# Recommender tower, one core: the rows of four small tables picked by TensorE in place of gathers

## The chip, the core and the metric

The kernel runs as one program on one core of a Trainium2 chip. The metric is the time of one execution on the device in microseconds (us). Three timed runs of the kernel before gave 606.38, 607.58 and 608.22 us, median 607.58. One more execution was profiled: it took 607.01 us, of which 605.2 us lie between its first and its last instruction (the span); the other 1.8 us lie outside the span.

## The reference

A batch of 2048 samples has 27 categorical features. For each, a row of 128 numbers is looked up in that feature's table; all 351 products between pairs of the 27 rows are taken; rows, pairs and 16 dense numbers go through three layers. Everything is float32.

```python
e = jnp.stack([tbl_f[ids[:, f]] for f in range(27)], axis=1)    # (2048, 27, 128)
inter = jnp.einsum('bfd,bgd->bfg', e, e)[:, I, J]               # pairs I < J: 351 numbers
h = jnp.concatenate([e.reshape(2048, -1), inter, dense_ctx], 1) # 3456 + 351 + 16 = 3823
h = jnp.maximum(h @ W_top1 + b_top1, 0.0)                       # 3823 -> 512
h = jnp.maximum(h @ W_top2 + b_top2, 0.0)                       # 512 -> 256
y = h @ W_top3                                                  # 256 -> 1
```

Tables 23 to 26, the last four, have 1000 rows each (512 KB); the others have from 1000 to 125000 rows.

## The kernel before, in words

The batch is cut in 16 tiles of 128 samples. The weights of the first layer stay on the chip for the whole run. Every engine has its own list of instructions, written out by hand in the order in which it runs; engines wait for each other by semaphores only. The lists are Python loops: the program has no scheduler.

**Gathers (GpSimd, shown as POOL, L193).** For each tile and feature one indirect DMA fetches 128 rows, one per sample, into `emb`: 27 a tile, 432 in all. `emb` holds one tile. The features are taken in groups of four (the last group of three), and the gathers of a group for the next tile wait until TensorE has turned that group of this tile.

**Turning and splitting.** TensorE (PE) transposes each gathered 128x128 block into one of two PSUM banks (`turn_group`, L206). ScalarE (ACT, L335) rounds the group to the reduced-precision format fp32r, the high part; VectorE (DVE, L404) subtracts it from the original, which gives the low part (both are `split_group`). Both parts are written into `emb_x`, where the features of one sample lie side by side. A split of the next tile may start only when all gram products of this tile are done, because it overwrites what they read.

**First layer (PE, L219 to L221).** Each feature takes three fp32r products of 128x512: high part by high weights, high by low, low by high. The products with the 368 other columns (pairs, dense numbers and the bias) come a tile later as three plain float32 products (`multiply_columns`, L265).

**Gram units (PE, L244).** The pair products of a tile are made in 16 units of two matmuls with 224 columns, each unit in one PSUM bank; three banks take turns. ScalarE copies the even units out (L367) and VectorE the odd ones (L414), four copies a unit. `BEFORE_UNIT` says how many features' first-layer products stand ahead of each unit.

**The tile after.** VectorE turns the copied blocks (`turn_blocks`, L420), adds the parts (L426), packs the pairs (L440) and does the last layer (L449, L452). PE transposes the columns (L257), and then the hidden values (`turn_h1`, L272), and makes the second layer (`layer_2`, L279) right behind the last gram unit of the next tile.

So a tile's work on PE is, in order: four groups of features with the next groups' transposes and the last tile's columns in between, then the 16 gram units with the other eleven features and the first two groups of the next tile between them, then the second layer of the last tile.

Of the kernel before, what the change touches and what calls it, by code (L numbers as in the profile page):

```python
# [5 lines left out]
def dlrm_tower_kernel(nc, dense_ctx, ids, tables, w_top1, b_top1, w_top2, b_top2, w_top3, out):  # L6
# [17 lines left out]

    GF = 4
    GROUPS = [list(range(f, min(f + GF, NF))) for f in range(0, NF, GF)]
    NG = len(GROUPS)
    COL_CHUNKS = [(c, min(P, NCOL - c)) for c in range(0, NCOL, P)]
# [15 lines left out]
    BANKS = 3  # L44

    ctx = ExitStack()
    with ctx:
# [11 lines left out]
        w_hi = sb("w_hi", [P, NF, H1], fp32r)  # L59
        w_lo = sb("w_lo", [P, NF, H1], fp32r)  # L60
# [10 lines left out]
        h1 = sb("h1", [P, H1])  # L71
        h1_t = sb("h1_t", [P, H1])
# [10 lines left out]

        stage = g_buf[:, 0:STAGES * H1].rearrange("p (s n) -> p s n", s=STAGES)
# [4 lines left out]
        ps_late = ps("ps_late", [P, 512])  # L89

# [5 lines left out]
        s_gather = [sem(f"s_gather{g}") for g in range(NG)]  # L96
# [33 lines left out]
        def turned_bank(n, g):  # L130
            return ps_t[:, n % 2, 0:GF * P].rearrange("p (b f) -> p b f", f=GF)[:, :, 0:len(GROUPS[g])]

# [16 lines left out]
        def _(sp):  # L149
# [10 lines left out]
            for c in range(NF):  # L160
                load_weights(c)

# [10 lines left out]
            for j in range(NJ):  # L173
                sp.dma_start(ctx_rows[j * Q:(j + 1) * Q, :, :].rearrange("p t c -> p (t c)"),
                             rows[j, :, :]).then_inc(s_ctx, 16)
            sp.wait_ge(s_y, TILES)
# [5 lines left out]
        def _(pool):  # L182
# [3 lines left out]
                               base=0, pattern=[[-1, P]], channel_multiplier=1).then_inc(s_ident, 1)  # L186
            pool.wait_ge(s_ids, 16)
            for t in range(TILES):
                for g in range(NG):
                    if t > 0:  # L190
                        pool.wait_ge(s_pe_t, NG * (t - 1) + g + 1)
                    for f in GROUPS[g]:
# [6 lines left out]
        def _(pe):  # L199
            def turn_group(t, g):  # L200
                n = NG * t + g
                pe.wait_ge(s_gather[g], (t + 1) * 16 * len(GROUPS[g]))
                if n >= 2:
                    pe.wait_ge(s_emb_lo, n - 1)
                for i, f in enumerate(GROUPS[g]):
                    last = pe.transpose(turned_bank(n, g)[:, :, i], emb[:, f * D:(f + 1) * D],  # L206
                                        ident[:, :])
                last.then_inc(s_pe_t, 1)

            def multiply(t, f):  # L210
# [3 lines left out]
                if f == GROUPS[g][0]:  # L214
                    pe.wait_ge(s_emb_lo, NG * t + g + 1)
# [44 lines left out]
            def multiply_columns(t):  # L260
                pe.wait_ge(s_cols_out, t + 1)
                if t == 0:
                    pe.wait_ge(s_w_late, 64)
# [20 lines left out]
            BEFORE_UNIT = [2, 1, 1, 0, 1, 1, 0, 1, 1, 0, 1, 1, 0, 1, 0, 0]  # L284
            assert len(BEFORE_UNIT) == UNITS and sum(BEFORE_UNIT) == NF - 4 * GF

            pe.wait_ge(s_ident, 1)
            turn_group(0, 0)
            turn_group(0, 1)
            for t in range(TILES):  # L290
                multiply_group(t, 0)
                turn_group(t, 2)
                multiply_group(t, 1)
                turn_group(t, 3)
                multiply_group(t, 2)
                if t > 0:
                    turn_columns(t - 1)
                turn_group(t, 4)
                if t > 0:
                    multiply_columns(t - 1)  # L300
                multiply_group(t, 3)
                turn_group(t, 5)
                if t > 0:
                    turn_h1(t - 1)
                turn_group(t, 6)
                f = 4 * GF
                for k in range(UNITS):
                    for _ in range(BEFORE_UNIT[k]):
                        multiply(t, f)
                        f += 1  # L310
# [12 lines left out]
        def _(act):  # L323
# [5 lines left out]
            def split_group(t, g):  # L329
                n = NG * t + g  # L330
                act.wait_ge(s_pe_t, n + 1)
                if t > 0:
                    act.wait_ge(s_emb_mm, n - NG + 1)
# [174 lines left out]
```

## Time and profile before

| | |
|---|---|
| median of three timed runs | 607.58 us |
| the profiled execution, and its span | 607.01 us, 605.2 us |
| PE busy | 539.0 us (89% of the span), 2576 matmul instructions |
| PE loading weights, beside that | 481.3 us |
| VectorE busy | 349.6 us (58%) |
| ScalarE busy | 233.7 us (39%) |
| GpSimd busy, its gathers | 416.7 us (69%) |
| memory read | 37.28 MB, 62 GB/s over the span |

A row of a timeline gives start and duration in us; "idle before" in brackets is how long the engine had nothing to do ahead of that instruction, and who ended it. Matmuls are pipelined: one that is "0.40" long is followed by the next after 0.24, so the work on PE is read from the distance between starts, and a float32 product appears as two instructions. "DVE" is VectorE, "ACT" ScalarE, "POOL" GpSimd, "PEld" the loading of weights for a matmul.

### The profile page before, as it was taken

Reading aid. Unit: us, or ns where it says so; the run is one execution under the profiler, and the core shown is the slowest. Engines: PE = TensorE matmul, PEld = TensorE weight load, DVE = VectorE, ACT = ScalarE, POOL = GpSimd, SP = SyncE. Lnnn points to the kernel's source line nnn. Section 1 sums busy time; section 2 is a strip of 40 time slices with the busy share of each in tenths; the row PEclk is TensorE's granted clock in tenths of the full one; section 3 lists DMA queues with packets and bytes.
Section 4 is the critical chain, followed back from the end, with each engine's and each line's share of the span. In section 5 each row is a group of like instructions: output and inputs, shape, how many; then the busy total and the mean of one; then the engine's idle time right before and its main releaser. Section 6 shows DMA issues by size and latency. Waiting matters only on the chain.

```text
span 605.2 us, 7902 instructions
## 1 busy us (share of the span) xinstructions
PE 539.0 (89%) x2576; PEld 481.3 (80%) x2576; DVE 349.6 (58%) x1165; ACT 233.7 (39%) x716; POOL 416.7 (69%) x438
## 2 busy tenths in 40 slices
PE   0758899999989999998999999999999999899965
PEld 0648788888988888897988888898888889798852
DVE  2653828366583837457482746648383755738381
ACT  2644244261524335162433426152433516243341
POOL 5777777777777777777777777777777777774000
PEclk9977899999999999999999999999999999999997
DMA  7682111111111111111111111111111111111000
GB/s 231 223 243 77 53 55 53 50 57 53 53 48 56 50 54 53 53 53 52 54 51 53 54 48 53 52 54 53 53 53 52 53 53 53 52 54 35 1 0 2
DMA packets 19436, 37.82 MB, mean 62 GB/s; under 512 B 7636, under 2 KB 8660, under 8 KB 19396
## 3 DMA queue, kind: packets, MB, share of 16 engines
q0 software_dynamic: 13824, 28.34, 16.1%
q1 hardware_dynamic: 5284, 8.72, 4.3%
q10 hardware_dynamic: 288, 0.26, 0.2%
q8 instruction: 21, 0.34, 0.2%
q14 instruction: 19, 0.16, 0.1%
HBM read 37.28 MB, written 0.01 MB: 62 GB/s over the span
## 4 chain that ended last, share of the span: by engine, by line
PE 71%; DVE 17%; POOL 4%; issue 4%; DMA 2%; ACT 1%; DVEq 0%
PE ps_acc L219 18%; PE ps_acc L220 14%; PE ps_acc L221 14%; DVE g_buf L420 9%; PE ps_gram L244 9%; PE ps_acc L265 8%; DVE g_buf L414 6%; PE ps_t L206 5%; POOL emb L193 4%; DVE emb_x L404 2%; PE ps_late L272 1%; DMA emb<-in_tbl,idx 1%; PE ps_late L257 1%; DMA idx<-in_ids 1%; ACT cols_t L343 1%
## 5 line engine op out<-in xcount | busy, mean ns | idle before, releaser
L193 POOL DMA_INDIRECT emb<-in_tbl,idx x432 | 416.0, 963 | 136.1 <-issue 129.5
L219 PE MATMUL ps_acc<-w_hi,emb_x 128*128 128x512 f32 x432 | 211.5, 490 | 22.9 <-DVE emb_x L404 22.9
L414 DVE COPY g_buf<-ps_gram 32x112 f32<-32x112 f32 x512 | 138.4, 270 | 85.7 <-PE ps_gram L244 75.1
L220 PE MATMUL ps_acc<-w_lo,emb_x 128*128 128x512 f32 x432 | 174.6, 404 | 0.0
L221 PE MATMUL ps_acc<-w_hi,emb_x 128*128 128x512 f32 x432 | 173.4, 401 | 0.0
L367 ACT ACTIVATE g_buf<-ps_gram 32x112 f32<-32x112 f32 x512 | 130.9, 256 | 86.9 <-PE ps_gram L244 82.4
L404 DVE TENSOR_TENSOR emb_x<-ps_t,emb_x 128x512 fp32r<-128x512 f32 (+1 forms) x112 | 74.6, 666 | 149.6 <-ACT emb_x L335 149.1
L219 PEld LDWEIGHTS ps_acc<-w_hi,emb_x 128*128 128x128 f32 x432 | 130.5, 302 | 35.9 <-issue 22.8
L220 PEld LDWEIGHTS ps_acc<-w_lo,emb_x 128*128 128x128 f32 x432 | 135.2, 313 | 2.6
L335 ACT ACTIVATE emb_x<-ps_t 128x512 fp32r<-128x512 f32 (+1 forms) x112 | 63.8, 583 | 180.6 <-PE ps_t L206 180.3
L221 PEld LDWEIGHTS ps_acc<-w_hi,emb_x 128*128 128x128 f32 x432 | 131.9, 305 | 1.1
L206 PE MATMUL ps_t<-ident,emb 128*128 128x128 f32 x432 | 67.4, 278 | 27.7 <-DMA emb<-in_tbl,idx 27.7
L244 PEld LDWEIGHTS ps_gram<-emb_x 128*128 128x128 f32 x512 | 82.2, 190 | 9.6 <-DVE emb_x L404 3.0
L244 PE MATMUL ps_gram<-emb_x 128*128 128x224 f32 x512 | 87.8, 278 | 0.0
L206 PEld LDWEIGHTS ps_t<-ident,emb 128*128 128x128 f32 x432 | 52.0, 143 | 33.0 <-issue 15.1
L420 DVE STREAM_TRANSPOSE g_buf<-g_buf 128x1792 f32<-128x1792 f32 x16 | 58.0, 3628 | 0.1
L265 PE MATMUL ps_acc<-w_cols,cols_t 128*128 128x512 f32 (+1 forms) x96 | 47.5, 632 | 3.7 <-ACT cols_t L343 3.7
L440 DVE TENSOR_TENSOR cols<-gram,g_buf 128x26 f32<-128x26 f32 (+25 forms) x416 | 39.7, 173 | 0.0
L265 PEld LDWEIGHTS ps_acc<-w_cols,cols_t 128*128 128x128 f32 (+1 forms) x96 | 17.7, 198 | 24.1 <-issue 16.4
L279 PE MATMUL ps_late<-w,h_t 128*128 128x256 f32 x128 | 30.4, 380 | 0.7 <-ACT h_t L356 0.7
L279 PEld LDWEIGHTS ps_late<-w,h_t 128*128 128x128 f32 x128 | 23.1, 190 | 3.4 <-ACT h_t L356 0.9
L350 ACT ACTIVATE h<-ps_acc 128x512 f32<-128x512 f32 x16 | 9.6, 598 | 41.6 <-PE ps_acc L265 41.6
(23 smaller groups left out, 120.0 us busy)
## 6 DMA issues: line engine op xcount, KB each, us to landing
g_buf<-in_W_top SPq DMA_DIRECT2D x27, 256.0 KB, 4.2
emb<-in_tbl,idx POOLq DMA_INDIRECT x432, 2.5
w_cols<-in_W_top SPq DMA_DIRECT2D x1, 512.0 KB
w<-in_W_top SPq DMA_DIRECT2D x1, 512.0 KB
w_cols<-in_W_top SPq DMA_DIRECT2D x1, 222.0 KB
idx<-in_ids SPq DMA_DIRECT2D x1, 216.0 KB, 5.2
b_rows<-in_b_top ACTq DMA_DIRECT2D x1, 128.0 KB, 4.4
w_rows<-in_W_top ACTq DMA_DIRECT2D x1, 128.0 KB, 5.6
```

The costliest lines, as they stand in the source:

```text
L193: pool.indirect_dma_start(out=emb[:, f * D:(f + 1) * D], out_offset=None, in_=tables[f], in_offset=bass.IndirectOffsetOnAxis(ap=idx[:, t, ...
L206: last = pe.transpose(turned_bank(n, g)[:, :, i], emb[:, f * D:(f + 1) * D], ident[:, :])
L219: pe.matmul(acc, emb_part(0, f), w_hi[:, f, :], start=(f == 0), stop=False)
L220: pe.matmul(acc, emb_part(0, f), w_lo[:, f, :], start=False, stop=False)
L221: last = pe.matmul(acc, emb_part(1, f), w_hi[:, f, :], start=False, stop=False)
L244: last = pe.matmul(ps_gram[:, n % BANKS, i * NJ * XW:(i + 1) * NJ * XW], gram_weights(q), gram_stream(q), start=True, stop=True)
L265: last = pe.matmul(ps_acc[:, t % 2, :], cols_t[0:k, n * P:(n + 1) * P], w_cols[0:k, n, :], start=False, stop=(n == NCC - 1))
L335: act.activation(group_part(0, g), turned_bank(n, g), ACT.Copy).then_inc(s_emb_hi, 1)
L367: last = act.activation(target, source, ACT.Copy)
L404: dve.tensor_tensor(group_part(1, g), turned_bank(n, g), group_part(0, g).bitcast(fp32), ALU.subtract).then_inc(s_emb_lo, 1)
L414: last = dve.tensor_copy(target, source)
L420: dve.transpose(g_turned.rearrange("p n f -> p (n f)"), g_raw.rearrange("p q n -> p n q")).then_inc(s_turned, 1)
```

## The change

The rows of features 23 to 26 are no longer gathered, except those of the first tiles. In each tile from 1 to 14 one of the four tables is loaded whole (125 partitions, each with eight rows of 128 numbers) and split into a high and a low part. A chunk of 125 table rows is used as the weights of a matmul whose moving operand is a matrix with a one where a sample's id is the row of the chunk. Eight chunks by two parts are sixteen matmuls of up to 512 columns, that is, four tiles of samples; they add up in a PSUM bank, and the sum is already transposed. ScalarE copies it to `e_off`. So each of the four tables is picked from once in four tiles, for the four tiles to come. In tiles 0 to 4 the features not yet picked (4, 4, 3, 2 and 1 of them: 14) are still gathered.

The ones are made by VectorE: it compares the ids, which a DMA has spread over the 125 partitions, with the row numbers of a chunk (`mark_ids`). The four features' first layer takes one plain float32 product each (`multiply_off`) in place of three of fp32r. The new sum needs a PSUM bank, so the gram units go through two banks in place of three. The second layer moves from behind unit 15 to behind unit 9, and the transposes of the hidden values from ahead of the units to behind unit 3. VectorE turns the blocks of the last tile after two splits, not after one.

```diff
-    BANKS = 3
+    BANKS = 2
...
+    PICKS = list(range(1, TILES - 1))
+    def picked(t):
+        return (t - 1) % NOFF
+    def pick_cols(t):
+        return 0 if t + NOFF < TILES else (t + 1) % NOFF * P
+    def gathered_off(t):
+        return list(range(NGAT + max(0, t - 1), NF)) if t <= NOFF else []
...
+            def load_table(b, t):
+                if b > 0:
+                    sp.wait_ge(s_tab_lo, b)
+                sp.dma_start(tab_raw[:, :], tables[NGAT + picked(t)].rearrange(
+                    "(p c) d -> p (c d)", c=NV)).then_inc(s_tab_raw, 16)
...
+            def pick(t, part):
+                b = t - PICKS[0]
+                lo = pick_cols(t)
+                for c in (2 * part, 2 * part + 1):
+                    pe.wait_ge(s_hot, NV * b + c + 1)
+                    if c == 0:
+                        pe.wait_ge(s_tab_lo, b + 1)
...
+                    pe.matmul(ps_pick[:, lo:], tab_hi[:, c * D:(c + 1) * D], ones[:, c % 2, lo:],
+                              start=(c == 0), stop=False)
+                    pe.matmul(ps_pick[:, lo:], tab_lo[:, c * D:(c + 1) * D], ones[:, c % 2, lo:],
+                              start=False, stop=(c == NV - 1)).then_inc(s_pick, 1)
+
+            def multiply_off(t, f):
+                j = f - NGAT
+                slot = t % NOFF * P
...
+                last = pe.matmul(ps_acc[:, t % 2, :], e_off[:, j, slot:slot + P], w_off[:, j, :],
+                                 start=False, stop=False)
...
             def gram_unit(t, k):
                 if k == 0:
-                    pe.wait_ge(s_emb_lo, NG * t + NG)
+                    pe.wait_ge(s_emb_lo, TURN[t, NG - 1] + 1)
+                    pe.wait_ge(s_off_lo, t + 1)
...
-            BEFORE_UNIT = [2, 1, 1, 0, 1, 1, 0, 1, 1, 0, 1, 1, 0, 1, 0, 0]
+            BEFORE_UNIT = [0, 1, 1, 1, 1, 1, 0, 1, 1, 0, 1, 1, 0, 1, 1, 0]
...
                 multiply_group(t, 1)
+                if t in PICKS:
+                    pick(t, 0)
                 turn_group(t, 3)
                 multiply_group(t, 2)
+                turn_group(t, 4)
+                multiply_group(t, 3)
                 if t > 0:
                     turn_columns(t - 1)
-                turn_group(t, 4)
+                turn_group(t, 5)
+                if t in PICKS:
+                    pick(t, 1)
+                if gathered_off(t):
+                    turn_group(t, NG)
                 if t > 0:
                     multiply_columns(t - 1)
...
                     gram_unit(t, k)
+                    if t > 0 and k == 3:
+                        turn_h1(t - 1)
+                    if t in PICKS and k in (4, 11):
+                        pick(t, 2 if k == 4 else 3)
+                    if t > 0 and k == 9:
+                        layer_2(t - 1)
                     if t + 1 < TILES and k in (8, 12):
                         turn_group(t + 1, (k - 8) // 4)
-                if t > 0:
-                    layer_2(t - 1)
...
+            def mark_ids(t, part):
+                b = t - PICKS[0]
+                lo = pick_cols(t)
+                if part == 0:
+                    dve.wait_ge(s_id_cols, ids_loaded(t))
+                for c in (2 * part, 2 * part + 1):
+                    if NV * b + c >= 2:
+                        dve.wait_ge(s_pick, NV * b + c - 1)
+                    dve.tensor_scalar(ones[:, c % 2, lo:], id_cols[:, lo:], row_no[:, c:c + 1],
+                                      None, ALU.is_equal).then_inc(s_hot, 1)
...
                     split_group(t, g)
-                    if t > 0:
-                        if g == 0:
+                    if g == 1:
+                        if t > 0:
                             turn_blocks(t - 1)
-                        if g == 1:
+                        if t in PICKS:
+                            split_table(t)
+                            mark_ids(t, 0)
```

PE at the end of a middle tile, before: `ps_gram` is a gram unit (two rows each; the last three units), `ps_late<-w,h_t` the second layer of the tile before, `ps_acc` a feature's first layer.

```order
L221 MATMUL ps_acc<-w_hi,emb_x 128x512
L244 MATMUL ps_gram<-emb_x 128x224 [waits s_act_raw]
L244 MATMUL ps_gram<-emb_x 128x224
L244 MATMUL ps_gram<-emb_x 128x224 [waits s_dve_raw]
L244 MATMUL ps_gram<-emb_x 128x224
L244 MATMUL ps_gram<-emb_x 128x224 [waits s_act_raw]
L244 MATMUL ps_gram<-emb_x 128x224
L279 MATMUL ps_late<-w,h_t 128x256 [waits s_h1_out]
L279 MATMUL ps_late<-w,h_t 128x256 x3
L219 MATMUL ps_acc<-w_hi,emb_x 128x512 [waits s_emb_lo,s_h1]
```

The same place after the change, from the transposes ahead of unit 13 to the first product of the next tile; `w_off,e_off` is a product of an off feature.

```order
L316 MATMUL ps_t<-ident,emb 128x128 [waits s_emb_lo,s_gather1]
L316 MATMUL ps_t<-ident,emb 128x128 x3
L347 MATMUL ps_acc<-w_off,e_off 128x512
L388 MATMUL ps_gram<-emb_x 128x224 [waits s_dve_raw]
L388 MATMUL ps_gram<-emb_x 128x224
L347 MATMUL ps_acc<-w_off,e_off 128x512
L388 MATMUL ps_gram<-emb_x 128x224 [waits s_act_raw]
L388 MATMUL ps_gram<-emb_x 128x224
L388 MATMUL ps_gram<-emb_x 128x224 [waits s_dve_raw]
L388 MATMUL ps_gram<-emb_x 128x224
L361 MATMUL ps_acc<-w_hi,emb_x 128x512 [waits s_emb_lo,s_h1]
```

The second layer no longer stands between the last unit and the next tile; units 13 and 14 each have a product of an off feature ahead of them.

VectorE at the start of a middle tile, before: `emb_x<-ps_t,emb_x` is a split, `g_buf<-g_buf` the turning of the last tile's blocks, `gram<-g_buf` the addition of its parts.

```order
L404 TENSOR_TENSOR emb_x<-ps_t,emb_x 128x128x4 [waits s_emb_hi]
L420 STREAM_TRANSPOSE g_buf<-g_buf 128x1792 [waits s_dve_raw,s_act_raw]
L404 TENSOR_TENSOR emb_x<-ps_t,emb_x 128x128x4 [waits s_emb_hi]
L426 TENSOR_TENSOR gram<-g_buf 128x729 [waits s_turned]
L436 COPY cols<-ctx_rows 128x16 [waits s_cols_t,s_sum]
```

After: `tab_lo` is the low part of the table, `ones` the marks of one chunk.

```order
L591 TENSOR_TENSOR emb_x<-ps_t,emb_x 128x128x4 [waits s_emb_hi] x2
L636 STREAM_TRANSPOSE g_buf<-g_buf 128x1792 [waits s_l2,s_dve_raw,s_act_raw]
L607 TENSOR_TENSOR tab_lo<-tab_raw,tab_hi 125x1024 [waits s_tab_hi]
L619 TENSOR_SCALAR ones<-id_cols,row_no 125x512 [waits s_pick,s_id_cols]
L619 TENSOR_SCALAR ones<-id_cols,row_no 125x512 [waits s_pick]
L591 TENSOR_TENSOR emb_x<-ps_t,emb_x 128x128x4 [waits s_emb_hi]
L642 TENSOR_TENSOR gram<-g_buf 128x729 [waits s_turned]
```

Two splits now run back to back, and four instructions stand ahead of the third.

## Rows read from the trace of the kernel before

**Rows 1.** Waits, whole span: engine, line, waited for; us in total, times, longest.
```profile
POOL emb L193 <- issue: 129.5, 425, 0.3
PE ps_t L206 <- DMA emb<-in_tbl,idx: 27.7, 5, 15.2
POOL emb L193 <- PE ps_t L206: 1.8, 6, 0.3
```

**Rows 2.** The stretch of one whole tile: length, busy us (count) by engine, clock, DMA.
```profile
core 0: us, PE busy (x) PEld busy (x) DVE busy (x) ACT busy (x) POOL busy (x), PEclk, DMA share, GB/s
308.72:343.36 34.64, 32.99 (x162) 29.75 (x162) 20.65 (x72) 13.57 (x43) 26.38 (x27) 1.00 0.17 52
```

**Rows 3.** Groups of instructions, whole span: busy us, mean ns; idle before.
```profile
L193 POOL DMA_INDIRECT emb<-in_tbl,idx x432 | 416.0, 963 | 136.1 <-issue 129.5 <-DMA idx<-in_ids 4.7 <-PE ps_t L206 1.8
L397 DVE TENSOR_TENSOR w_lo<-g_buf,w_hi 128x512 fp32r<-128x512 f32 x27 | 17.3, 692 | 5.7 <-ACT w_hi L326 5.7
L436 DVE COPY cols<-ctx_rows 128x16 f32<-128x16 f32 x16 | 2.8, 177 | 0.5
```

**Rows 4.** Timeline of PE: one feature, four transposes, the columns of a middle tile.
```profile
279.74 0.40 PE L219 MATMUL ps_acc<-w_hi,emb_x 128*128 128x512 f32 x1
...
280.45 0.40 PE L219 MATMUL ps_acc<-w_hi,emb_x 128*128 128x512 f32 x1
...
281.16 0.60 PE L206 MATMUL ps_t<-ident,emb 128*128 128x128 f32 x4
281.52 0.58 PE L219 MATMUL ps_acc<-w_hi,emb_x 128*128 128x512 f32 x1
...
285.70 2.85 PE L265 MATMUL ps_acc<-w_cols,cols_t 128*128 128x512 f32 x6 [0.20 <-ACT cols_t L343]
...
288.62 0.40 PE L220 MATMUL ps_acc<-w_lo,emb_x 128*128 128x512 f32 x1
```

**Rows 5.** Timeline of PE across the end of tile 7.
```profile
305.16 0.83 PE L244 MATMUL ps_gram<-emb_x 128*128 128x224 f32 x6
305.82 1.89 PE L279 MATMUL ps_late<-w,h_t 128*128 128x256 f32 x8
308.72 0.58 PE L219 MATMUL ps_acc<-w_hi,emb_x 128*128 128x512 f32 x1 [1.00 <-DVE emb_x L404]
...
312.74 0.61 PE L219 MATMUL ps_acc<-w_hi,emb_x 128*128 128x512 f32 x1 [0.45 <-DVE emb_x L404]
```

**Rows 6.** Timeline of VectorE over the same place.
```profile
305.57 2.27 DVE L414 COPY g_buf<-ps_gram 32x112 f32<-32x112 f32 x8 [0.56 <-PE ps_gram L244]
307.88 0.69 DVE L404 TENSOR_TENSOR emb_x<-ps_t,emb_x 128x512 fp32r<-128x512 f32 x1
308.49 3.62 DVE L420 STREAM_TRANSPOSE g_buf<-g_buf 128x1792 f32<-128x1792 f32 x1
312.03 0.66 DVE L404 TENSOR_TENSOR emb_x<-ps_t,emb_x 128x512 fp32r<-128x512 f32 x1
```

**Rows 7.** Timeline of PE, first tile: after short idle; last group; start of tile 1.
```profile
24.56 0.66 PE L206 MATMUL ps_t<-ident,emb 128*128 128x128 f32 x4 [1.86 <-DMA emb<-in_tbl,idx]
...
47.10 0.90 PE L206 MATMUL ps_t<-ident,emb 128*128 128x128 f32 x3 [4.96 <-DMA emb<-in_tbl,idx]
...
50.36 0.60 PE L244 MATMUL ps_gram<-emb_x 128*128 128x224 f32 x2
...
65.33 0.80 PE L219 MATMUL ps_acc<-w_hi,emb_x 128*128 128x512 f32 x1 [2.65 <-DVE emb_x L404]
65.92 0.63 PE L220 MATMUL ps_acc<-w_lo,emb_x 128*128 128x512 f32 x1
66.35 0.63 PE L221 MATMUL ps_acc<-w_hi,emb_x 128*128 128x512 f32 x1
```

**Rows 8.** The stretch behind the start of tile 1; columns as in Rows 2.
```profile
65.30:68.50 3.20, 3.17 (x8) 2.51 (x9) 3.20 (x1) 0.00 (x0) 2.59 (x3) 0.50 0.20 61
```

**Rows 9.** A DMA issue of SP: count, KB each, median us to landing.
```profile
g_buf<-in_W_top SPq DMA_DIRECT2D x27, 256.0 KB, 4.2
```

More of the change, by code:

```diff
@@ L25, in dlrm_tower_kernel, with members @@
     GF = 4
-    GROUPS = [list(range(f, min(f + GF, NF))) for f in range(0, NF, GF)]
+    NOFF = 4
+    NGAT = NF - NOFF
+    GROUPS = [list(range(f, min(f + GF, NGAT))) for f in range(0, NGAT, GF)]
     NG = len(GROUPS)
+    NV = 8
+    VP = tables[NGAT].shape[0] // NV
+    assert all(tables[f].shape[0] == NV * VP for f in range(NGAT, NF)) and VP <= P
+    PICKS = list(range(1, TILES - 1))
[5 more added lines that the diff above has]
+        return list(range(NGAT + max(0, t - 1), NF)) if t <= NOFF else []
+    TURNS = [(t, g) for t in range(TILES) for g in range(NG + (t <= NOFF))]
+    TURN = {tg: n for n, tg in enumerate(TURNS)}
+    def members(t, g):
+        return GROUPS[g] if g < NG else gathered_off(t)
     COL_CHUNKS = [(c, min(P, NCOL - c)) for c in range(0, NCOL, P)]
@@ L55, in sem @@
             return ctx.enter_context(nc.semaphore(name))
[L59 to L60 removed]
+        w_hi = sb("w_hi", [P, NGAT, H1], fp32r)
+        w_lo = sb("w_lo", [P, NGAT, H1], fp32r)
+        w_off = sb("w_off", [P, NOFF, H1])
         w_cols = sb("w_cols", [P, NCC, H1])
@@ L89, in dlrm_tower_kernel @@
         ps_late = ps("ps_late", [P, 512])
+        ps_pick = ps("ps_pick", [P, NOFF * P])
+        id_rows = nc.dram_tensor("id_rows", (NOFF * TILES, P), fp32, kind="Internal").ap()
         s_ids = sem("s_ids")
@@ L95, in dlrm_tower_kernel @@
         s_w_late = sem("s_w_late")
-        s_gather = [sem(f"s_gather{g}") for g in range(NG)]
+        s_gather = [sem(f"s_gather{g}") for g in range(NG + 1)]
+        s_row_int = sem("s_row_int")
+        s_row_no = sem("s_row_no")
+        s_id_f = sem("s_id_f")
+        s_id_t = sem("s_id_t")
+        s_id_out = sem("s_id_out")
+        s_id_rows = sem("s_id_rows")
+        s_id_cols = sem("s_id_cols")
+        s_tab_raw = sem("s_tab_raw")
+        s_tab_hi = sem("s_tab_hi")
+        s_tab_lo = sem("s_tab_lo")
+        s_hot = sem("s_hot")
+        s_pick = sem("s_pick")
+        s_e_off = sem("s_e_off")
+        s_off_hi = sem("s_off_hi")
+        s_off_lo = sem("s_off_lo")
+        s_off_mm = sem("s_off_mm")
         s_zero = sem("s_zero")
@@ L128, in group_part, with turned_bank, off_part, off_rows @@
             return emb_x[:, part, :, GROUPS[g][0]:GROUPS[g][-1] + 1]
-        def turned_bank(n, g):
-            return ps_t[:, n % 2, 0:GF * P].rearrange("p (b f) -> p b f", f=GF)[:, :, 0:len(GROUPS[g])]
+        def turned_bank(t, g):
+            bank = ps_t[:, TURN[t, g] % 2, 0:GF * P].rearrange("p (b f) -> p b f", f=GF)
+            return bank[:, :, 0:len(members(t, g))]
+        def off_part(part):
+            return emb_x[:, part, :, NGAT:NF]
+        def off_rows(t):
+            slot = t % NOFF * P
+            return e_off[:, :, slot:slot + P].rearrange("p f b -> p b f")
+        def id_runs(t):
+            last = min(t + NOFF, TILES - 1)
+            turn = min(last, t + NOFF - (t + 1) % NOFF)
+            return [(a, z) for a, z in ((t + 1, turn), (turn + 1, last)) if a <= z]
+        def ids_loaded(t):
+            return 16 * sum(len(id_runs(u)) for u in PICKS if u <= t)
+        def gathers_done(t, g):
+            return 16 * sum(len(members(u, g)) for u in range(t + 1))
         def gram_weights(q):
@@ L186, in _ @@
                                base=0, pattern=[[-1, P]], channel_multiplier=1).then_inc(s_ident, 1)
+            pool.iota(row_int[:, :], pattern=[[1, NV]], base=0, channel_multiplier=NV
+                      ).then_inc(s_row_int, 1)
             pool.wait_ge(s_ids, 16)
             for t in range(TILES):
-                for g in range(NG):
+                for g in range(NG + 1):
+                    if not members(t, g):
+                        continue
                     if t > 0:
-                        pool.wait_ge(s_pe_t, NG * (t - 1) + g + 1)
-                    for f in GROUPS[g]:
+                        pool.wait_ge(s_pe_t, TURN[t - 1, g] + 1)
+                    for f in members(t, g):
                         pool.indirect_dma_start(
```

174 lines of the change are left out of this document (139 added, 35 removed).

## The prediction

> **What bounds the kernel now.** I read the totals of the page first, then the waits, then one whole tile, then the timelines across one tile's end. Two engines look like the bound. POOL has 432 gathers of 963 ns with 129.5 us of issue between them [rows 1, 3], so (416.0 + 129.5) / 432 = 1.26 us each, 34.1 us for the 27 of a tile. A tile lasts 34.64 us [rows 2]. The reader is to see how close these two are, and then who waits for whom: POOL waits for PE only 1.8 us in all, but PE waits for gathers only 27.7 us in 5 places [rows 1], all of them in the first tile. After it no gather is ever late. PE has 32.99 us of work in the 34.64 us of a tile [rows 2]; the other 1.65 us are three waits: 1.00 at the start of a tile, 0.45 ahead of the second group, 0.20 ahead of the columns [rows 4, 5]. So PE's own list sets the pace, and POOL just keeps up. A gather taken away is worth nothing after tile 0; a matmul added costs its whole length.
>
> The wait at a tile's start is the one with a chain: the first split may come only after the last unit. Unit 15 starts at 305.16 + 2 x 0.22 = 305.60 (three units begin within 0.66 us), VectorE copies units 13 and 15 from 305.57 to 307.84, splits from 307.88, and PE goes on at 308.72 [rows 5, 6]. That is 3.12 us from unit 15 to the next tile, of which the second layer fills 1.89.
>
> **The change, for a middle tile (5 to 11).**
>
> Gathers: 4 fewer, 23 x 1.26 = 29 us of POOL in a tile, beside a PE list that gets longer. Worth 0.
>
> Picks: 16 matmuls of 512 columns. The pitch of such a matmul now is (280.45 - 279.74) / 3 = 0.236 us [rows 4]; 16 x 0.236 = **+3.78**. They lie on PE, where nothing hides them. Lower bound: a pass of a float32 product, 0.223 (next term), gives 3.57; upper bound: the pitch at the low clock, 0.43 [rows 7], 6.9. I take 0.236, the same kind of instruction.
>
> Off features: before, three fp32r products, 0.71. After, one float32 product. Three of these and one fp32r product go from 285.70 to 288.62 [rows 4], so (2.92 - 0.236) / 3 = 0.89 each, or 0.223 a pass. 4 x (0.89 - 0.71) = **+0.73**; between other units' short matmuls it could be 0.85 to 1.0, so +0.6 to +1.2. The Trainium skill (FP8 and Floating Point Precision, TensorE Precision Notes) says that true FP32 takes four passes through the array, which speaks against the swap of three products for one. By that rule, an estimate, an off feature would take 4/3 of 0.71, and the tile 0.2 us more than the row gives; the trace agrees with the direction, at 0.89 against 0.71.
>
> Transposes: four fewer, 281.52 - 281.16 = **-0.36** [rows 4].
>
> Two small waits go, the 0.45 and the 0.20: **-0.65**. The first goes since both splits now run ahead of the turning of the blocks. What is late next is the third split. From the end of the first split at 308.49 VectorE has: a split 0.60, the turning 3.55, the table's low part, two marks, a split. A subtraction of 512 elements takes 0.69, or 0.61 from its start to the next one's [rows 3, 6]. I take 0.65 for a mark, and for the table part with its 1024 elements 1.3. Marks are ready at 314.6 and 315.25, the split at 315.9. PE starts at 308.72, needs 2.97 for a group, 0.36 for transposes and 3.05 for the next: it wants the marks at 315.1 and 315.6 and, with 0.95 for the picks, the split at 316.4. It fits with 0.35 to 0.5 us to spare, so I take 0. Bounds: a mark costs between 0.18 (nothing but a fixed part, as the copies of 16 elements [rows 3]) and 1.3 (twice a split), the latter stalling PE by about 1.4. The Trainium skill (VectorE: DVE Perf Modes, Mode 2x_2P) says an fp32 op with a single tensor source in SBUF may run at two elements a cycle. By that rule a mark, an estimate, is half my value, the spare grows to over 1 us and the sum stays; no row here shows such an op, and it lowers only the chance of the stall.
>
> The tile's end: the second layer now stands in the unit phase, as work of its own: 1.89 less the overlap of matmul ends, 1.8. The chain without it: copy of unit 15 begins 0.41 after the unit's start (305.57 - 305.16), takes 1.12 (half of 2.27), the split and its way to PE 0.84 (308.72 - 307.88), 2.4 in all with the hand-over. Unit 13 is copied earlier here, because two off products now lie between it and unit 15. So 2.45 + 1.8 - 3.12 = **+1.13**. If ScalarE's copy of unit 14 is late, 0.3 more.
>
> Two banks: a unit may begin only when the copy of the one two back is done: 0.41 + 1.12 + 0.07 = 1.6 us from start to start. A unit is 0.22, a feature between units 0.82 with its switch. Two of each give 2.08: no wait. Where no feature stands between (units 6, 9, 12, 15) it is 1.26, but the second layer, picks or transposes lie in most of these places; unit 7 waits 0.34 and unit 15 0.2. **+0.55**, bounds 0 and 2.5 (every place with no feature waiting in full, marks ahead of a copy).
>
> Queued behind the wait of unit 0 for the off features' split are all units of the tile; that split (0.65) lies on VectorE ahead of the fourth group's, some 9 us before PE gets there. Tables and ids go over SP's queue, 512 KB and about 250 KB a tile; a table is asked for a tile ahead, and a transfer of 256 KB lands in 4.2 us [rows 9]. I count nothing.
>
> Sum: 3.78 + 0.73 - 0.36 - 0.65 + 1.13 + 0.55 = **+5.2 us a tile**, to 39.8.
>
> **The rest.** Tiles 1 to 11: 11 x 5.2 = 57.2. Tiles 1 to 4 turn 10 blocks that middle tiles do not, with four switches: +1.6. Tiles 12 to 14 pick for 3, 2 and 1 tiles of samples: 3 x 5.2 less 1.5 quarters of 3.78 (5.7), but short matmuls gain less than their columns, so less 4.2: +11.4. Tile 15 has no picks and no end: 0.73 - 0.36 - 0.65 + 1.8 + 0.55 = +2.1, and VectorE's tail starts 0.8 earlier. Tile 0: the last group lands at 47.10 as now; then transposes, a copy, two splits, so unit 0 begins at about 50.3, as it does now (50.36) [rows 7], but two features fewer are done. Behind it 32 gram matmuls and switches 5.0, 7 x 0.71, 4 x 0.89, two transposes 0.8, banks 0.55, low clock 1.6: unit 15 at 65.4 to 66.5, next tile at 68.3 against 65.33, less the 1.4 of low clock that is paid there now: +2.3 with the upper value. Together 57.2 + 1.6 + 11.4 + 2.1 - 0.8 + 2.3 = 73.8. The profiled execution took 607.01 with a span of 605.2; 607.01 + 73.8 = 680.8, and the median is 0.57 above it: 681.4. I say **681**.
>
> **Rivals.**
>
> *The clock falls at each tile's end.* At the end of tile 0 no second layer fills the gap: PE idles 2.65 us, and the next 3.2 us run at 0.50 of the clock, 1.2 GHz, with a pitch of 0.43 in place of 0.236 [rows 7, 8]. That costs 7.3 matmuls x 0.19 = 1.4 us. Later tiles idle 1.00 and keep 1.00 of the clock [rows 2]; after an idle of 1.86 four transposes took 0.66 together, where at the low clock three took 0.90 [rows 7]. After the change the idle is 2.45 less the last unit's 0.45, 2.0 us: nearer to the harmless row, but between. If the clock falls at all 15 ends: 681 + 21 = **702**. The Trainium skill (TensorE: Matmul & The Clock Gate, A second HAM failure mode) tells of a kernel that cycles through PSUM banks, idles briefly and often, and loses clock by it; the trace before, with three banks and such gaps, stays at 1.00.
>
> *Banks and VectorE stall more.* The upper bounds come half true, 1 us a tile: +14, **695**. For it: only 0.35 us to spare at the marks, and VectorE gets 6 us more work a tile. Against it: that makes 27 of 40.
>
> *PE's list is cheaper than it looks.* Picks at 0.223, no bank waits, the chain at the tile's end hidden better: 1.2 us a tile less, **664**.
>
> *The other side: gathers set the pace after all.* POOL's 34.1 is close enough to 34.64 that a hidden coupling could pace PE. Then four gathers fewer give up to 5 us a tile, and PE falls to its own work. It decides only if what is added to PE's list is under the 1.65 us of idle; picks would have to run at under 0.1 us each. Price: 15 x 1.65 = 25 less, **582**, or 600 with half of the idle kept.
>
> *The change does nothing:* only if what goes (the 1.65 us of idle, the transposes) just pays for picks that run in part beside other matmuls, **607**.
>
> **How the numbers follow.** Forecast 0.56 (669 to 692), clock 0.20 (693 to 715), stalls 0.13 (688 to 705), cheaper list 0.07 (655 to 668), the other side 0.03, nothing 0.01. The range leaves out the faster side, half of the cheap case and the upper half of the clock's: 665 to 706. A measurement of this kernel tells 0.3%, about 2 us, from no change: slower by more 0.96, faster 0.03, within it 0.01.
>
> **What would show it.** Tiles of 39 to 41 us at a clock of 1.00; PE busy at 590 us or more; picks with a pitch of 0.23 to 0.24; the wait for VectorE at a tile's first product at 2.0 us and none at the second; small waits for copies at units 7 and 15; POOL idle for 5 us or more a tile, waiting for PE's transposes. Stretches at half clock behind each tile's end would make the first rival right; waits ahead of the first pick or the third group the second; a tile under 34.6 us would make the whole reading wrong.

## The result and the profile after

The changed kernel takes 684.69 us (median of ten runs, 682.48 to 687.02) where the kernel before, on the same chip, takes 608.09 us. The ratio is 1.126, with a 95% interval of 1.1236 to 1.1284: slower by 76.6 us. The forecast was 681, in a range of 665 to 706. The profiled execution took 686.06 us with a span of 684.3.

The page of the changed kernel, totals and slices of the span (engine, busy us, share, instructions; one digit is a fortieth of the span, in tenths):

```profile
PE 604.2 (88%) x2687; PEld 502.1 (73%) x2687; DVE 415.6 (61%) x1295; ACT 260.1 (38%) x740; POOL 385.3 (56%) x389
...
PEclk9959999999999999999999999999999999999985
```

PE grew by 65 us of busy time, VectorE by 66, and POOL has 31 us less. Its waits, to be held against [rows 1]:

```profile
POOL emb L303 <- PE ps_t L316: 111.7, 37, 5.8
POOL emb L303 <- issue: 109.8, 344, 5.2
...
PE ps_acc L361 <- DVE emb_x L591: 30.3, 15, 2.0
...
PE ps_t L316 <- DMA emb<-in_tbl,idx: 18.8, 6, 8.5
...
PE ps_gram L388 <- DVE g_buf L628: 2.5, 15, 0.2
```

POOL waits for PE 111.7 us where it waited 1.8: the time that the gathers no longer take, and the 79 us by which the span grew, have become idle time of POOL. PE waits for the first split of a tile 15 times, 2.0 us each.

Two stretches of one whole tile each, then the first 4.3 us of each of them; the columns are length, busy us (count) by engine, granted clock, DMA share, GB/s:

```profile
core 0: us, PE busy (x) PEld busy (x) DVE busy (x) ACT busy (x) POOL busy (x), PEclk, DMA share, GB/s
312.21:350.94 38.73, 36.40 (x169) 30.93 (x170) 25.40 (x81) 15.55 (x47) 22.90 (x24) 1.00 0.21 60
350.94:391.26 40.32, 37.99 (x170) 31.75 (x170) 25.47 (x81) 15.55 (x47) 23.68 (x24) 0.96 0.20 57
...
312.21:316.51 4.30, 4.30 (x20) 4.22 (x21) 4.30 (x3) 1.67 (x4) 0.60 (x2) 1.00 0.06 17
350.94:355.24 4.30, 4.30 (x11) 3.55 (x12) 4.30 (x3) 0.99 (x2) 0.17 (x1) 0.60 0.06 16
```

This is the reading on which the rest turns. The work of the two tiles is the same, and both begin behind the same 2.03 us of idle. One begins at the full clock and lasts 38.73 us, against 34.64 in [rows 2]. In the other the clock falls to 1.2 GHz after the first two or three matmuls and stays there for some 3.4 us, and it lasts 40.32. A fall of the clock costs 1.59 us. It happened behind 9 of the 15 tile ends in this execution.

The timeline of PE in tile 7 and at the start of tile 8: a unit, a feature of three products and the next unit; four matmuls of a pick; the off products and their units; the end of the tile.

```profile
332.53 0.38 PE L388 MATMUL ps_gram<-emb_x 128*128 128x224 f32 x2
...
333.57 0.38 PE L388 MATMUL ps_gram<-emb_x 128*128 128x224 f32 x2
...
335.25 0.40 PE L337 MATMUL ps_pick<-ones,tab_hi 125*128 125x512 f32 x1
...
336.18 0.40 PE L361 MATMUL ps_acc<-w_hi,emb_x 128*128 128x512 f32 x1
...
337.33 0.52 PE L361 MATMUL ps_acc<-w_hi,emb_x 128*128 128x512 f32 x1
...
338.49 0.49 PE L388 MATMUL ps_gram<-emb_x 128*128 128x224 f32 x2 [0.17 <-DVE g_buf L628]
...
342.25 1.02 PE L347 MATMUL ps_acc<-w_off,e_off 128*128 128x512 f32 x2
342.70 0.78 PE L388 MATMUL ps_gram<-emb_x 128*128 128x224 f32 x2
343.32 1.03 PE L347 MATMUL ps_acc<-w_off,e_off 128*128 128x512 f32 x2
...
347.52 1.39 PE L388 MATMUL ps_gram<-emb_x 128*128 128x224 f32 x4
350.94 0.58 PE L361 MATMUL ps_acc<-w_hi,emb_x 128*128 128x512 f32 x1 [2.03 <-DVE emb_x L591]
...
351.97 0.63 PE L361 MATMUL ps_acc<-w_hi,emb_x 128*128 128x512 f32 x1
352.40 0.63 PE L362 MATMUL ps_acc<-w_lo,emb_x 128*128 128x512 f32 x1
```

Four matmuls of a pick take 336.18 - 335.25 = 0.93 us, or 0.232 each. A unit with an off product takes 343.32 - 342.25 = 1.07, a unit with a feature of three products 1.04. At 351.97 the pitch is 0.43: the low clock.

### The profile page after: what moved, and what is told of

Same layout as the page of the kernel before. It is cut to its first block and busy times, and to the rows that moved or that the text cites. A ratio compares the mean times of both kernels' runs of the same rounds, so it can differ in the third digit from the quotient of the medians.

```text
span 684.3 us, 8306 instructions
## 1 busy us (share of the span) xinstructions
PE 604.2 (88%) x2687; PEld 502.1 (73%) x2687; DVE 415.6 (61%) x1295; ACT 260.1 (38%) x740; POOL 385.3 (56%) x389
## 5 line engine op out<-in xcount | busy, mean ns | idle before, releaser
L303 POOL DMA_INDIRECT emb<-in_tbl,idx x382 | 384.6, 1007 | 226.3 <-PE ps_t L316 111.7
L361 PE MATMUL ps_acc<-w_hi,emb_x 128*128 128x512 f32 x368 | 178.9, 486 | 30.3 <-DVE emb_x L591 30.3
L363 PE MATMUL ps_acc<-w_hi,emb_x 128*128 128x512 f32 x368 | 154.2, 419 | 0.0
L388 PE MATMUL ps_gram<-emb_x 128*128 128x224 f32 x512 | 130.6, 341 | 10.3 <-issue 5.2
L361 PEld LDWEIGHTS ps_acc<-w_hi,emb_x 128*128 128x128 f32 x368 | 111.8, 304 | 35.3 <-issue 30.6
L363 PEld LDWEIGHTS ps_acc<-w_hi,emb_x 128*128 128x128 f32 x368 | 113.2, 308 | 2.9
L490 ACT ACTIVATE emb_x<-ps_t 128x512 fp32r<-128x512 f32 x96 | 54.1, 580 | 157.2 <-PE ps_t L316 156.8
L591 DVE TENSOR_TENSOR emb_x<-ps_t,emb_x 128x512 fp32r<-128x512 f32 x96 | 62.5, 664 | 64.1 <-ACT emb_x L490 63.5
L347 PE MATMUL ps_acc<-w_off,e_off 128*128 128x512 f32 x128 | 65.7, 595 | 0.0
L619 DVE TENSOR_SCALAR ones<-id_cols,row_no 125x512 fp32r<-125x512 f32 (+3 forms) x112 | 46.6, 458 | 0.5
L337 PE MATMUL ps_pick<-ones,tab_hi 125*128 125x512 f32 (+3 forms) x112 | 42.5, 383 | 0.0
L339 PE MATMUL ps_pick<-ones,tab_lo 125*128 125x512 f32 (+3 forms) x112 | 41.4, 373 | 0.0
```

What stands on the lines that cost most here:

```text
L303: pool.indirect_dma_start(out=emb[:, f * D:(f + 1) * D], out_offset=None, in_=tables[f], in_offset=bass.IndirectOffsetOnAxis(ap=idx[:, t, ...
L347: last = pe.matmul(ps_acc[:, t % 2, :], e_off[:, j, slot:slot + P], w_off[:, j, :], start=False, stop=False)
L361: pe.matmul(acc, emb_part(0, f), w_hi[:, f, :], start=(f == 0), stop=False)
L363: last = pe.matmul(acc, emb_part(1, f), w_hi[:, f, :], start=False, stop=False)
L388: last = pe.matmul(ps_gram[:, n % BANKS, i * NJ * XW:(i + 1) * NJ * XW], gram_weights(q), gram_stream(q), start=True, stop=True)
L490: act.activation(group_part(0, g), turned_bank(t, g), ACT.Copy).then_inc(s_emb_hi, 1)
```

## Experiments

All ratios are to the kernel before, run on the same chip. Two theories run through them. A: PE's own list sets the pace, gathers only keep up, and the idle at a tile's end lets the clock fall. The rivals: the gathers or VectorE set the pace, or the clock falls for another reason.

**1. `l2_back`: the second layer back behind unit 15.**

```diff
-                    if t > 0 and k == 9:
-                        layer_2(t - 1)
                     if t + 1 < TILES and k in (8, 12):
                         turn_group(t + 1, (k - 8) // 4)
+                if t > 0:
+                    layer_2(t - 1)
```

> The changed kernel with one edit: the second layer again stands behind unit 15, not behind unit 9. Theory A (PE's list sets the pace, and the idle at a tile's end lets the clock fall): the second layer's 1.73 us go from the unit phase into the wait that is there anyway, 15 times, 26 us, and with 0.3 us of idle left the clock stays up at the ten tile ends at which it falls now, 1.59 us each, 16 us: 684.7 - 42 = 643 us, the mean granted clock near 0.975. Rival B (the clock falls because of the float32 products or the picks, not of the idle): only the 26 us, 659 us, clock still 0.95. Rival C (the chain of gathers or of VectorE sets the pace): within 5 us of 685.

Measured: 646.46 us (644.11 to 646.98), ratio 1.0644 [1.0602, 1.0687]; mean clock 0.981. One tile and its first 4.3 us, and the row of PE at a tile's start:

```profile
core 0: us, PE busy (x) PEld busy (x) DVE busy (x) ACT busy (x) POOL busy (x), PEclk, DMA share, GB/s
332.42:369.42 37.00, 36.41 (x170) 30.77 (x170) 25.58 (x81) 15.59 (x47) 22.60 (x24) 1.00 0.23 62
332.42:336.72 4.30, 4.30 (x20) 4.22 (x21) 4.30 (x3) 1.67 (x4) 1.53 (x3) 1.00 0.11 31
```
```profile
332.42 0.59 PE L361 MATMUL ps_acc<-w_hi,emb_x 128*128 128x512 f32 x1 [0.30 <-DVE emb_x L591]
```

The tile is 38.73 - 37.00 = 1.73 us shorter, which is exactly the second layer's length, and PE idles 0.30 where it idled 2.03. That makes 26 us; the other 12 came from the clock, which no longer falls. Half of what the change costs came from this one move. Theory A holds; B's 659 and C's 685 do not.

**2. `fill_gap`: the same idle filled with work that nobody uses.**

```diff
+    FILL = 7
...
+                if t > 0:
+                    if t >= 2:
+                        pe.wait_ge(s_h1, t - 1)
+                    for _ in range(FILL):
+                        pe.matmul(ps_acc[:, t % 2, :], w_hi[:, 0, 0:P], w_hi[:, 0, :],
+                                  start=True, stop=True)
                 multiply_group(t, 0)
```

> The changed kernel with seven extra fp32r matmuls behind unit 15 of each tile, into the bank that the next tile's first product starts anew; their result is never used. They fill 1.65 of the 2.03 us that PE idles there and change nothing else. Theory A (the idle costs clock): the clock stays up at all tile ends, ten times 1.59 us come back: 669 us, clock near 0.975. Rival B (the fall has another cause): 685 us, clock 0.95. If PE's added work delays the next tile: 690 or more.

Measured: 670.58 us (670.23 to 671.11), ratio 1.1041 [1.0997, 1.1085]; mean clock 0.980.

```profile
core 0: us, PE busy (x) PEld busy (x) DVE busy (x) ACT busy (x) POOL busy (x), PEclk, DMA share, GB/s
306.69:345.49 38.80, 38.10 (x177) 32.16 (x177) 25.51 (x81) 15.55 (x47) 22.90 (x24) 1.00 0.20 60
345.49:349.79 4.30, 4.30 (x19) 4.21 (x20) 4.30 (x3) 1.60 (x4) 0.54 (x2) 1.00 0.06 15
```

Float32 products, picks and two banks are all still there, and 105 matmuls were added; yet the time fell by 14 us, and all 15 tiles begin at a clock of 1.00. So the clock falls only where the idle is there: 0.40 us of it are left here, and what else the change brought does not make it fall by itself. `half_picks`, which keeps the 2.03 us of idle, ran beside it on the same chip with mean clocks of 0.956 to 0.966 in its four executions, against 0.980 to 0.982 here. Whether the idle would make the clock fall without the rest of the change was not tried. (The expectation counts ten falls; by the stretches of all tiles there are nine, and the kernel's tail ran at 1.2 GHz as well.)

**3. `half_picks`: the eight products with the low part of the table left out.**

```diff
-                    pe.matmul(ps_pick[:, lo:], tab_hi[:, c * D:(c + 1) * D], ones[:, c % 2, lo:],
-                              start=(c == 0), stop=False)
-                    pe.matmul(ps_pick[:, lo:], tab_lo[:, c * D:(c + 1) * D], ones[:, c % 2, lo:],
-                              start=False, stop=(c == NV - 1)).then_inc(s_pick, 1)
+                    pe.matmul(ps_pick[:, lo:], tab_hi[:, c * D:(c + 1) * D], ones[:, c % 2, lo:],
+                              start=(c == 0), stop=(c == NV - 1)).then_inc(s_pick, 1)
```

> The changed kernel without the eight products of a pick with the low part of the table, so that the picked rows have the reduced precision only. All marks, table splits and transfers stay. Theory A (picks lie on PE at full length): 8 x 0.232 us in a full pick, 12.5 full picks' worth in all, 23 us less: 661 us, if the clock falls at as many tile ends as before. Rival C (VectorE's marks or the transfers set the pace): no change, 685 us.

Measured: 660.00 us (658.17 to 662.93), ratio 1.0873 [1.0818, 1.0929].

```profile
core 0: us, PE busy (x) PEld busy (x) DVE busy (x) ACT busy (x) POOL busy (x), PEclk, DMA share, GB/s
301.62:338.65 37.03, 34.71 (x161) 29.37 (x162) 25.40 (x81) 15.52 (x47) 23.13 (x24) 1.00 0.22 62
```

A tile at full clock is 38.73 - 37.03 = 1.70 us shorter, against 8 x 0.232 = 1.86 of matmuls taken away; VectorE's 25.4 us are the same as before. Picks lie on the path at nearly their whole length. In this execution the clock fell behind 7 of 15 tile ends, not 9, so some 3 us of the 24.7 are clock.

**4. `fewer_gathers`: the kernel before with 60 of 432 gathers taken away.**

```diff
+        def fetched(t, g):
+            return [f for f in GROUPS[g] if t == 0 or f < NF - 4]
...
-                    for f in GROUPS[g]:
+                    for f in fetched(t, g):
```

> The kernel before, in which the rows of features 23 to 26 are gathered for the first tile only; the later tiles use those old rows again. 60 of 432 gathers go, nothing on PE, VectorE and ScalarE changes. Theory A (PE's list sets the pace, gathers only keep up): no change, within 1 us of the kernel before. Rival D (gathers set the pace): up to 5 us a tile less for POOL, until PE's own waits bind, 580 to 595 us.

Measured: 608.67 us (606.31 to 609.56), ratio 1.0006 [0.9984, 1.0028].

```profile
POOL emb L196 <- issue: 103.5, 337, 1.1
POOL emb L196 <- PE ps_t L209: 74.6, 34, 6.0
```

POOL works 62 us less and waits 73 us more. The gathers that the change removes were worth nothing that can be measured (the interval reaches 0.3% from no change): the whole of its price buys nothing.

**5. `two_banks`: the kernel before with two gram banks.**

```diff
-    BANKS = 3
+    BANKS = 2
```

> The kernel before with two gram banks in place of three and nothing else changed, so its old order of features and units stays. A unit may begin 1.6 us after the one two places ahead. In the old order units 13, 14 and 15 stand together, so unit 15 waits 1.6 - 0.44 = 1.15 us; units 4, 7, 10 and 12 wait 0.1 to 0.35 each. Theory A (PE's list and this chain): about 2.0 us a tile, of which up to 1 us may fall into the wait at the tile's end, so +1.2 to +2.2 us a tile, 627 to 643 us. Rival (a third bank is spare): within 2 us of the kernel before. The changed kernel, with its other order, shows only 0.17 us of such waits a tile.

Measured: 637.30 us (636.28 to 638.42), ratio 1.0491 [1.0462, 1.0520], so 1.9 us a tile. Two of the waits in a tile, the second of them at unit 15:

```profile
309.08 0.49 PE L244 MATMUL ps_gram<-emb_x 128*128 128x224 f32 x2 [0.18 <-DVE g_buf L414]
...
320.39 0.49 PE L244 MATMUL ps_gram<-emb_x 128*128 128x224 f32 x2 [0.99 <-DVE g_buf L414]
```

The 0.99 is what the trace shows as idle. From start to start unit 15 comes 1.15 us late, as the expectation had it: the modelled end of a matmul of a unit lies 0.16 us behind the place where the next one starts when nothing holds it (0.27 long, 0.11 from start to start), and that part of the wait does not show.

In the old order the third bank is worth 30 us. The changed kernel loses it too, but its new order (a product ahead of units 13 and 14, the second layer behind unit 9, picks behind 4 and 11) leaves a delay at units 7 and 15 only. Read from start to start it is 0.34 + 0.30 = 0.64 us a tile, not the 0.17 that shows as idle. Unit 7 begins 338.49 - 337.33 = 1.16 us after its feature, where a feature takes 0.82 (1.04 less the unit's 0.22). Unit 15 begins 0.92 after unit 14, where a unit behind an off product takes 0.62 (343.32 - 342.70), and it begins just as VectorE's copy of unit 13 ends, at 348.38:

```profile
348.44 0.48 PE L388 MATMUL ps_gram<-emb_x 128*128 128x224 f32 x2
```
```profile
347.26 1.12 DVE L628 COPY g_buf<-ps_gram 32x112 f32<-32x112 f32 x4 [1.53 <-PE ps_gram L388]
```

In `l2_back`, where the second layer is gone from behind unit 9, both delays are the same: the spread of features and picks over the units saves most of what the bank was worth, and the second layer's place is not needed for it.

**6. `off_float32`: one float32 product for each of the last four features, in the kernel before.**

```diff
+                if f >= NF - 4:
+                    last = pe.matmul(acc, emb_part(0, f).bitcast(fp32), w_hi[:, f, :].bitcast(fp32),
+                                     start=False, stop=False)
```

> The kernel before, in which features 23 to 26 take one float32 product of the high parts in place of three fp32r products, so their low parts are left out. The prediction's term: 0.18 us a feature, 0.73 a tile, +12 us. The changed kernel's trace shows such a product and a unit in 1.07 us against 1.04 for a feature of three: 0.03 a feature, +2 us. The weights here are read from every 32nd element, in the changed kernel from neighbouring ones; if that matters for a float32 product, more than +12 us.

Measured: 618.43 us (615.47 to 619.18), ratio 1.0162 [1.0130, 1.0193]: 9.8 us by the ratio, 10.9 between the medians. A middle tile lasts 35.27 us for 34.64, so 0.16 a product, near the prediction's 0.18 and not at the 0.03 of the changed kernel.

```profile
306.60 1.14 PE L220 MATMUL ps_acc<-w_hi,emb_x 128*128 128x512 f32 x2
307.17 0.78 PE L248 MATMUL ps_gram<-emb_x 128*128 128x224 f32 x2
307.79 0.60 PE L206 MATMUL ps_t<-ident,emb 128*128 128x128 f32 x4
```

Unit and product take 307.79 - 306.60 = 1.19 us here, 1.07 in the changed kernel. The two differ in how the stationary operand lies: every 32nd element of `emb_x` here, neighbours in `e_off` there. That this is what makes the 0.12 us was not tried by itself.

**7 and 8. `splits_first` and `splits_first_2`: the order without the picks.** The change holds two edits of order that cost nothing: VectorE turns the blocks later, and a feature more stands ahead of unit 14. They were put on the kernel before, with three banks and all gathers. In `splits_first` the feature comes from ahead of unit 0, as in the change; in `splits_first_2` from ahead of unit 13.

```diff
-            BEFORE_UNIT = [2, 1, 1, 0, 1, 1, 0, 1, 1, 0, 1, 1, 0, 1, 0, 0]
+            BEFORE_UNIT = [1, 1, 1, 0, 1, 1, 0, 1, 1, 0, 1, 1, 0, 1, 1, 0]   # splits_first
+            BEFORE_UNIT = [2, 1, 1, 0, 1, 1, 0, 1, 1, 0, 1, 1, 0, 0, 1, 0]   # splits_first_2
...
-                        if g == 0:
-                            turn_blocks(t - 1)
                         if g == 1:
+                            turn_blocks(t - 1)
                             add_parts(t - 1)
-                            pack_pairs(t - 1, 0, 10)
                         if g == 2:
+                            pack_pairs(t - 1, 0, 10)
```

> The kernel before with the two parts of the change's order that cost nothing: VectorE turns the blocks after two splits, not after one, and one feature moves from ahead of unit 0 to ahead of unit 14. No picks, three banks, all 432 gathers. Theory A: the 0.45 us wait goes, and the 1.00 at a tile's start shrinks to about 0.3, since unit 13 is copied earlier: up to 1.1 us a tile off PE's 34.64. Then the gathers bind at 432 x 1.26 us: a tile of 34.2, so about 6 us less, 602 us, with PE waiting for gathers for the first time. If the gathers do not bind: 15 x 1.1 = 17 us less, 591 us. If the later packing delays the columns: 608 us or more.

Measured: 604.73 us (601.28 to 605.40), ratio 0.9943 [0.9920, 0.9966].

```profile
308.71 0.58 PE L219 MATMUL ps_acc<-w_hi,emb_x 128*128 128x512 f32 x1 [0.62 <-DVE emb_x L404]
...
327.88 0.49 PE L244 MATMUL ps_gram<-emb_x 128*128 128x224 f32 x2 [0.59 <-DVE emb_x L404]
```

The 0.45 is gone and the 1.00 became 0.62, but a wait of 0.59 came ahead of unit 0, which needs the split of the last group: with one feature fewer in front of it, it comes too early. The 602 us of the expectation nearly came out, but for this wait and not for the gathers.

> As splits_first, but the two features ahead of unit 0 stay (one feature moves from ahead of unit 13 to ahead of unit 14 instead), since in splits_first PE waits 0.59 us ahead of unit 0. Theory A: that wait goes, and PE alone would need 33.8 us a tile; the gathers need 34.2. So the gathers bind for the first time: 602 us, with PE waiting for gathers in the late tiles. If the gathers have more room than I think: 15 x 0.8 = 12 us under the kernel before, 596 us.

Measured: 593.96 us (590.53 to 595.28), ratio 0.9772 [0.9743, 0.9801]: 13 us under the kernel before, the fastest version here that fetches all rows. A middle tile, and the one place after the first tile where PE waits for a gather:

```profile
core 0: us, PE busy (x) PEld busy (x) DVE busy (x) ACT busy (x) POOL busy (x), PEclk, DMA share, GB/s
301.75:335.30 33.55, 32.73 (x161) 29.71 (x162) 20.87 (x72) 13.55 (x43) 25.32 (x28) 1.00 0.21 53
```
```profile
521.76 0.55 PE L206 MATMUL ps_t<-ident,emb 128*128 128x128 f32 x3 [0.98 <-DMA emb<-in_tbl,idx]
```

A tile is 33.55 us, less than the 34.1 that its gathers need on average. So POOL, which is ahead of PE after the first tile, loses its lead little by little, and the lead lasts until the second last tile, which takes 34.66 us for this wait. My expectation took the slower rate for the time at once and forgot the lead. Of the 1.09 us that a middle tile gains, 0.69 is the wait ahead of the second group, from start to start, and 0.38 the shorter idle at the tile's start (0.62 for 1.00); the two edits were not tried one without the other.

**9 and 10. The same two, with 60 gathers fewer** (the edit of experiment 4).

> The same new order on the kernel before, and the rows of features 23 to 26 gathered for the first tile only (old rows used later). Theory A (with the new order the gathers bind): now the whole 1.1 us a tile comes out, 591 us, some 10 us under the kernel with the same order and all gathers. Rival (gathers bind nowhere): the same time as that kernel.

Measured: 603.72 us (602.87 to 604.35), ratio 0.9939 [0.9916, 0.9962]: the same as `splits_first`. The rival was right.

> As splits_first_2, with the rows of features 23 to 26 gathered for the first tile only (old rows used later). Theory A (gathers bind in splits_first_2): 5 to 6 us faster than it, 596 us, no wait for gathers after the first tile. Rival (gathers bind nowhere): the same time as splits_first_2.

Measured: 591.76 us (590.03 to 594.12), ratio 0.9752 [0.9723, 0.9781]. The difference to `splits_first_2` is 2.2 us with intervals that overlap, so it is not shown to be there; 5 to 6 us are excluded. In the traces the second last tile lasts 33.58 us here and 34.66 there: that one wait, 1.1 us, is what can be seen of the gathers in the fastest version.

## Why the prediction was right, and where it was not

**What bounds: right.** Gathers worth nothing (experiment 4), PE's list at full length (experiment 3), no wait for marks, tables or ids. A mark took 0.42 us from start to start (two in 317.26 to 318.09), not my 0.65, in a tile that begins at 312.21 at the full clock:

```profile
317.26 0.91 DVE L619 TENSOR_SCALAR ones<-id_cols,row_no 125x512 fp32r<-125x512 f32 x2
318.09 0.68 DVE L591 TENSOR_TENSOR emb_x<-ps_t,emb_x 128x512 fp32r<-128x512 f32 x1
```
```profile
318.59 0.40 PE L337 MATMUL ps_pick<-ones,tab_hi 125*128 125x512 f32 x1
```

Both marks were ready at about 318.1 and PE asked for the first at 318.59: 0.5 us to spare, the upper end of my 0.35 to 0.5. The split behind them ends at 318.77 and is wanted at 319.88. The rival of stalls fell. The Trainium skill (VectorE: DVE Perf Modes, Mode 2x_2P) gives half of my value for such an op; the trace agrees with that nearly, at 0.39 to 0.42.

**The idle of 2.0 us at a tile's end: right**, 2.03 at every one of 14 ends.

**The sum of a middle tile: 5.2 forecast, 4.09 measured** (38.73 - 34.64). By my own sign, tiles of 39 to 41 us at a clock of 1.00, that is a miss: at the full clock a middle tile lasts 38.73. Term by term, from start to start: picks 3.71 for 3.78, transposes -0.36 as forecast, the tile's end with the second layer 1.12 for 1.13 (2.51 from unit 15 to the next tile, 1.73 for the second layer), and the banks 0.64 for 0.55, at the two units that I had named. Two terms were mis-sized.

The off features: 0.73 forecast, 4 x 0.03 = 0.12 measured. I took 0.89 for a float32 product that bears its own switching, and set it against 0.71, which is a feature in the middle of a group. But the off features stand between units, and there a feature of three products takes 0.82 and the float32 product 0.85 (1.07 - 0.22). The rule of the Trainium skill (FP8 and Floating Point Precision, TensorE Precision Notes) on four passes, by which the term would have been larger still, was further off than the row.

The two small waits: -0.65 forecast, -1.13 measured. I took the idle in the brackets for the whole of each, and it leaves out what the modelled ends of the matmuls hide. These are the rows of the kernel before:

```profile
311.69 0.60 PE L206 MATMUL ps_t<-ident,emb 128*128 128x128 f32 x4
...
319.53 0.60 PE L206 MATMUL ps_t<-ident,emb 128*128 128x128 f32 x4
320.33 2.85 PE L265 MATMUL ps_acc<-w_cols,cols_t 128*128 128x512 f32 x6 [0.20 <-ACT cols_t L343]
```

Four transposes take 0.36 [rows 4]. The second group begins at 312.74 [rows 5], 1.05 after its transposes, so 0.69 is lost where the brackets say 0.45; ahead of the columns 0.80 - 0.36 = 0.44 is lost where they say 0.20. Both are gone in the changed kernel. With these values the six terms give 4.10. Together the two were 1.1 us a tile too high, some 15 us of the kernel.

**The clock: forecast to stay up, wrong at 9 of 15 ends.** This is the step that failed: the idle of 2.0 us at a tile's end was priced at nothing beside its own length. 2.0 us lay between the harmless 1.86 and the harmful 2.65 of [rows 7], and I gave the fall at every end 0.20. What happened lies between both: 9 x 1.59 = 14.3 us, and it differs from run to run (mean clocks from 0.949 to 0.960 in twelve executions). Experiment 2 shows that it does not happen without the idle.

**The first tiles: 1.6 forecast, 4.1 measured.** Less their clock, tiles 1 to 4 last 40.32, 39.92, 39.56 and 39.20. I had put the splits of the off features at 0.65 and hidden them behind the columns' products. They take 1.1 on both engines, and so does the copy:

```profile
85.86 1.04 DVE L598 COPY e_off<-ps_t 128x512 f32<-128x512 f32 x1 [0.17 <-PE ps_t L316]
88.08 1.05 DVE L602 TENSOR_TENSOR emb_x<-e_off,emb_x 128x512 fp32r<-128x512 f32 x1 [1.17 <-ACT emb_x L516]
```
```profile
89.23 0.46 PE L388 MATMUL ps_gram<-emb_x 128*128 128x224 f32 x2 [0.83 <-issue]
```

PE stands 0.83 us ahead of unit 0 in tile 1, until the second of these is done.

**The tail: 1.3 forecast, 4.8 measured.** From the start of tile 15 to the end it is 58.8 us for 54.0. The last matmuls ran at 1.2 GHz:

```profile
675.89 1.11 PE L416 MATMUL ps_late<-ident,gram 128*128 128x128 f32 x4 [0.69 <-ACT gram L530]
677.69 3.78 PE L423 MATMUL ps_late<-w,g_buf 128*128 128x256 f32 x8 [0.69 <-ACT g_buf L536]
```

In `fill_gap`, after the same 9.00 us of idle, they took 0.66 and 1.99, and the whole stretch 55.6 us. So some 3 of the 3.5 us that the forecast missed here are clock. I had left that out.

**The account of the span.** Forecast 73.8 over before. Less 15.5 for 14 tiles priced 1.11 too high, plus 14.3 for nine falls of the clock, 2.5 for the first tiles, 3.5 for tile 15 and the tail, less 0.3 for tiles 12 to 14. Plus 0.9 for the start: tile 1 begins 4.15 us later, and tiles 1 to 14 of the kernel before last only 0.9 more than 14 x 34.64, where I had taken off 1.4 for their low clock, so the start costs 3.2 and not 2.3. That makes 79.2, and the spans differ by 79.1. So the time of 681 came out within 4 us because a price that was too high and a loss that was left out are nearly the same size. The direction and the bound were read from the trace; the last digits were luck.

## What to carry to other kernels

Two engines at the same rate are not both the bound: see which of them waits for the other, and price what is taken from the one that never made anyone wait at nothing. Work that stands in a wait costs nothing where it is; before moving it out, count both its length and what the bare wait then does to the clock. Read the price of a wait from start to start, not from the idle in the brackets. Where a change bundles a new mechanism with a new order, try the order alone: here the whole made the kernel 12.6% slower, and its order of VectorE's work with one feature moved, put on the kernel before, made it 2.3% faster.

## What the runs showed that I had not expected

The clock after 2.03 us of idle is not decided by the idle alone: with the same idle ahead of each tile it fell behind 9, and with half of the picks behind 7, of 15 ends, while with 0.30 or 0.40 us it fell behind none. Also, a subtraction of 512 elements that reads `e_off` (elements of neighbouring features 2 KB apart) takes 1.05 to 1.11 us on VectorE, where the same shape read from PSUM takes 0.66. That `e_off` lies in SBUF is not the reason: the table's subtraction, with all three operands in SBUF and side by side, takes 1.17 to 1.22 us for 1024 elements. That the distance of the elements is the reason was not tried by itself.
